# One token group's attention steps one piece sooner, the third group's picking moved, and most clock fillers of the last tail taken out

**Trace summary.** How to read it: one execution, slowest core, us unless ns; L and a number is a source line. 1 busy time by engine, 2 the same in 40 slices (tenths; PEclk the granted TensorE clock), 3 DMA queues, 4 the chain that set the end, 5 groups by cost and what they waited for, 6 DMA issues and landing times.

```text
span 373.8 us, 5772 instructions; the slowest of 8 cores (367.8 to 373.8 us)
## 1 busy us (share of the span) xinstructions
PE 307.4 (82%) x2183; PEld 215.5 (58%) x2183; DVE 222.2 (59%) x476; ACT 146.9 (39%) x412; POOL 17.6 (5%) x32
## 2 busy tenths in 40 slices
PE   0443856887796899999988789999999899989987
PEld 0000012232232226669977777588988778979987
DVE  0355879878878881525776744873887583235122
ACT  2000002420521341326645235935686346337553
POOL 2000000000000000003000200240000002000000
PEclk9999599896999599899999899999999989999999
DMA  7999999999999999952993186000057400003890
GB/s 184 323 342 341 345 344 339 335 327 330 342 344 344 347 319 327 322 186 64 281 346 133 30 231 204 2 0 2 0 174 226 167 0 2 0 2 99 291 270 25
DMA packets 16301, 77.45 MB, mean 207 GB/s; under 512 B 1809, under 2 KB 2321, under 8 KB 15378
## 3 DMA queue, kind: packets, MB, share of 16 engines
q1 hardware_dynamic: 16274, 77.09, 63.0%
HBM read 77.02 MB, written 0.07 MB: 206 GB/s over the span
## 4 chain that ended last, share of the span: by engine, by line
PE 50%; DMA 26%; DVE 14%; ACT 6%; issue 2%; POOL 0%; SPq 0%; DVEq 0%; ACTq 0%
PE banks L179 48%; DMA big<-tok_w 20%; DMA wslot<-ffn 6%; DVE big L257 5%; ACT big L1299 2%; DVE big L1327 1%; DVE stat L298 1%; ACT weights L488 1%; DVE eg L1099 1%; ACT big L1307 1%; POOL big L1273 0%; PE banks L328 0%; SPq L223 0%; DVE xT L311 0%; DVE hN L826 0%
## 5 line engine op out<-in xcount | busy, mean ns | idle before, releaser
L257 DVE TENSOR_TENSOR big<-big,weights 128x1536 f32<-128x1536 f32 (+1 forms) x54 | 90.9, 1698 | 38.0 <-DMA big<-tok_w 37.1
L179 PE MATMUL banks<-big,side 128*32 128x512 f32 (+1 forms) x330 | 68.2, 705 | 46.3 <-DVE big L257 46.3
L179 PE MATMUL banks<-weights 128*128 128x128 f32 (+3 forms) x590 | 80.1, 358 | 0.7 <-ACT weights L488 0.7
L179 PEld LDWEIGHTS banks<-weights 128*128 128x128 f32 (+2 forms) x590 | 56.9, 171 | 30.8 <-issue 25.6
L179 PEld LDWEIGHTS banks<-big,side 128*32 128x32 f32 x330 | 10.2, 117 | 81.8 <-DVE big L257 65.5
L179 PE MATMUL banks<-wslot,hid 128*128 128x128 f32 x324 | 43.3, 278 | 0.9 <-DVE zN L765 0.5
L179 PE MATMUL banks<-xT,wslot 128*128 128x128 f32 x280 | 38.9, 285 | 5.3 <-DMA wslot<-ffn 2.0
L179 PEld LDWEIGHTS banks<-wslot,hid 128*128 128x128 f32 x324 | 39.8, 194 | 1.4 <-DVE hid L751 0.6
L179 PEld LDWEIGHTS banks<-xT,wslot 128*128 128x128 f32 x280 | 35.0, 198 | 7.0 <-DVE hid L751 3.6
L179 PE MATMUL banks<-big 128*128 128x128 f32 (+5 forms) x182 | 28.1, 317 | 0.8 <-DVE big L1022 0.4
L765 DVE SCALAR_TENSOR_TENSOR hN<-banks,gate,hN 128x128 f32<-128x128 f32 x27 | 9.5, 351 | 29.0 <-PE banks L179 29.0
(11 more groups left out here) (365 smaller groups left out, 330.5 us busy)
## 6 DMA issues: line engine op xcount, KB each, us to landing
big<-tok_w SPq DMA_DIRECT2D x51, 768.0 KB, 15.4
wslot<-ffn SPq DMA_DIRECT2D x36, 512.0 KB, 5.6
weights<-pack SPq DMA_DIRECT2D x3, 1193.5 KB, 22.0
wslot<-ffn SPq DMA_DIRECT2D x9, 384.0 KB, 7.8
weights<-pack SPq DMA_DIRECT2D x1, 2934.5 KB, 15.6
weights<-tok_m SPq DMA_DIRECT2D x1, 1728.0 KB, 15.8
weights<-pack SPq DMA_DIRECT2D x1, 1194.0 KB, 10.3
weights<-pack SPq DMA_DIRECT2D x1, 1116.0 KB, 12.1
```

The costliest lines, as they stand in the source:

```text
L179: return nc.tensor.matmul(o, l, r, start=start, stop=stop, skip_group_check=True, **kw)
L257: o.tell(V.tensor_tensor(w, w, m.unsqueeze(2).to_broadcast([128, n, ET, D]), ALU.mult), "tok_masked")
```

**Timings so far.**

| | before |
|---|---|
| time, median of 3 runs | 373.9 us (373.74 to 376.32) |
| time of the profiled execution | 375.61 us |
| its span, slowest core (core 3) | 373.8 us |
| spans of the 8 cores | 367.8 to 373.8 us |
| granted TensorE clock, by core | 0.936 to 0.954 |
| busy: TensorE, weight load, VectorE, ScalarE | 307.4, 215.5, 222.2, 146.9 us |
| DMA | 77.45 MB, mean 207 GB/s |
| shares of the chain of waits | PE 50%, DMA 26%, DVE 14%, ACT 6% |

**Computes.**

```python
def _L0_tok_ref(x, weight, bias, mask):              # x (64, 5000), weight (16, 5000, 128)
    W = weight * mask[None, :, :]
    return jnp.einsum('bg,egp->bep', x, W) + bias[None, :, :]

def _L0_attn_ref(x, ...):
    lin = lambda h, W, b: jnp.einsum('bti,oi->bto', h, W) + b
    ctx_f = softmax(lin(x, W_qf, b_qf) * lin(x, W_kf, b_kf)) * lin(x, W_vf, b_vf)
    Q_t, K_t, V_t = lin(x, W_qt, b_qt), lin(x, W_kt, b_kt), lin(x, W_vt, b_vt)
    scores_t = jnp.einsum('bti,btj->btij', Q_t, K_t)
    return ctx_f + jnp.einsum('btij,btj->bti', softmax(scores_t), V_t)

h = _L0_tok_ref(x, ...)
h = h + _L0_attn_ref(_layernorm(h), ...)
...                                # then an expert layer and three more pairs of layers
```

**Change tried.** Every hidden step from the second on stands one piece sooner, on TensorE and VectorE. The picking of groups 0 and 1 follows piece 9 and not piece 10; that of group 2 leaves the pieces and stands behind the last product of group 3. In the last group's pieces 6 fillers go. The tail behind them had 21 fillers, in groups of 3, 3, 6, 3, 2, 2 and 2; it now has 10: 2 ahead of the step `a0_xt`, the 6 ahead of the scores, and 2 ahead of the last picking.

```diff
--- before.py
+++ after.py
@@ -285,8 +285,6 @@
                 o.tell(last, "tok_used")
                 if g:
                     a0_hidden_pe(pe, o, g - 1, u - first_piece[g])
-                if g == GROUPS - 1 and 9 < u - first_piece[g] < 12:
-                    keep_warm(3, bank(0, 0, 128))
 
 
         def rstd_act(o, var, eps, dst, name):
@@ -409,49 +407,46 @@
         def a0_hidden_pe(pe, o, g, i):
             if i == 0:
                 a0_turn_pe(pe, o, g)
+            elif i == 1:
+                a0_natb_pe(pe)
             elif i == 2:
-                a0_natb_pe(pe)
+                a0_xt_pe(pe, o, g)
             elif i == 3:
-                a0_xt_pe(pe, o, g)
-            elif i == 4:
                 a0_proj_pe(pe, o, g)
-            elif i == 6:
+            elif i == 5:
                 a0_args_pe(pe, o, g, 0)
                 a0_args_pe(pe, o, g, 1)
-            elif i == 7:
+            elif i == 6:
                 a0_args_pe(pe, o, g, 2)
                 a0_weigh_pe(pe, o, g, 0)
-            elif i == 8:
+            elif i == 7:
                 a0_args_pe(pe, o, g, 3)
                 a0_weigh_pe(pe, o, g, 1)
-            elif i == 9:
+            elif i == 8:
                 a0_weigh_pe(pe, o, g, 2)
                 a0_weigh_pe(pe, o, g, 3)
-            elif i == 10:
+            elif i == 9 and g < GROUPS - 2:
                 a0_pick_pe(pe, o, g)
 
         def a0_pe(pe, o):
             g = GROUPS - 1
-            keep_warm(3, bank(0, 0, 128))
+            a0_pick_pe(pe, o, g - 1)
             a0_turn_pe(pe, o, g)
             a0_natb_pe(pe)
             mm(bank(5, 0, 384), ones1[:, :], natb[:, 256:640], True, False)
+            keep_warm(2, bank(0, 0, 128))
             a0_xt_pe(pe, o, g)
-            keep_warm(3, bank(0, 0, 128))
             a0_proj_pe(pe, o, g)
             pe.wait_ge(*done("a0_xall", GROUPS))
             o.tell(mm(bank(5, 0, 384), xT[:, :], W("a0_nat", 256, 640), False, True), "a0_f")
             keep_warm(6, bank(4, 0, 128))
             a0_args_pe(pe, o, g, 0)
             a0_args_pe(pe, o, g, 1)
-            keep_warm(3, bank(4, 0, 128))
             a0_args_pe(pe, o, g, 2)
             a0_weigh_pe(pe, o, g, 0)
             a0_args_pe(pe, o, g, 3)
             a0_weigh_pe(pe, o, g, 1)
-            keep_warm(2, bank(4, 0, 128))
             a0_weigh_pe(pe, o, g, 2)
-            keep_warm(2, bank(4, 0, 128))
             a0_weigh_pe(pe, o, g, 3)
             keep_warm(2, bank(4, 0, 128))
             a0_pick_pe(pe, o, g)
@@ -522,11 +517,11 @@
                                    ALU.mult), "a0_mask")
 
         def a0_hidden_dve(dve, o, g, i):
-            if i == 2:
+            if i == 1:
                 a0_h_dve(dve, o, g)
-            elif i == 3:
+            elif i == 2:
                 a0_xn_dve(dve, o, g)
-            elif i == 5:
+            elif i == 4:
                 a0_q_dve(dve, o, g)
 
         def a0_dve(dve, o):
```

**Outcome.** Faster: a run takes 1.3% less time than it did.

The changed kernel takes 370.13 us (median of 4 runs, 369.48 to 371.3) against 374.19 us for the kernel before (4 runs, 373.74 to 376.32). The ratio is 0.987, with a 95% interval of 0.9834 to 0.9906: 4.1 us less, within the predicted range. The profiled execution took 369.94 us; its spans are 362.1 to 368.1 us by core, where before they were 367.8 to 373.8. All ratios here come from undisturbed executions alone, so they can differ a little from the quotient of two medians.

What follows compares the result with a forecast made beforehand. The stream bounds the last group's masks, but TensorE's queue behind them sets the end. Gains of 3.4 (3.9 less 0.5), 0.8 and 1.5 us sum to 5.7, less 1.0 for the clock: 4.7 us, so 369.2 us, range 366.5 to 372.6.

Steps and rivals of the forecast that it cites:

- The backlog: Last group's pieces: steps and fillers in TensorE's queue ahead of the last products; copy of sums 3.9 us sooner.
- 0.5 us given back by the picking behind the last product: Before the turn: picking takes 1.1 us against the copy's 0.60 us, which leaves 3.4 us of the backlog's gain.
- 2.3 us from the tail's fillers: Exposed tail: 3 fillers gone ahead of the projection save 0.8 us, 7 between scores and last picking 1.5 us.
- 1.0 us lost to the clock: Tail: with 17 fewer fillers the clock probably falls to 0.50 again or for longer; 1.0 us taken off.
- The tail shifts, and all behind it with it: After the tail: everything later shifts with it, so the gain of 4.7 us should reach the end.
- The route by which the time would have been 375 us: Last pieces through weighing: TensorE idles, stays at 0.50, 10 us become 16 or more; slower by over 1%: 0.06.

Runs made afterwards that it cites:

- the two variants with the shift that ran beside it: The changed kernel with the tail's fillers put back, ratio 0.9946 to the kernel before, and with the third group's picking back in the pieces, ratio 0.9897.

**Why the prediction was right, and where its sum was not.**

The forecast was 369.2 us, 4.7 us less than before; the measured 370.13 us is 4.1 us less (ratio 0.987, 0.9834 to 0.9906), and both kernels run and traced a second time (the second pair) gave 0.9909 (0.9874 to 0.9943). The main cause is the one forecast: before, TensorE still had earlier attention steps and fillers to work off when the last mask was done, and the last products stood behind them in its queue; now it has almost nothing left there. The last sums could be copied 4.65 us after the last mask before (mean of the 8 cores; 4.27 us in the second pair) and 0.62 us after it now (1.23 us). That is 4.0 and 3.0 us of the 5.0 and 3.4 us by which the way from the last mask to the reciprocal behind the last picking became shorter in the traces. The clock does not explain it: in the second pair TensorE stood at 0.50 for about as long among the pieces (6.0 us per core before, 6.4 after; in the first pair 6.4 and 4.3).

- **The backlog, forecast at 3.9 us: 1.6 for the six fillers among the last pieces, 1.1 for the third group's picking, 1.2 for the steps that stand one piece sooner.** Right in size: 4.0 and 3.0 us. With the six fillers taken out alone the backlog fell by 1.6 us, with the picking moved alone by 1.55 us (each with a standard error of some 0.5 us, so the picking may well be worth its 1.1). With the steps moved one piece sooner alone it was 2.45 us, some 2 us less, but against traces from other sets of runs, whose stream ended 2.7 us earlier. The three do not add up: their sum is over 5 us, and no core of any kernel came under 0.54 us, of which the last product takes 0.4. The failed part of this step is that I added the 1.2 us of the shift as its own. With the shift undone and the rest of the change kept, the backlog was 1.25 us, 0.6 to 0.7 us more than in the two variants with the shift that ran beside it. The ratio to the kernel before was 0.9896 then, and 0.9897 with the picking put back among the pieces: neither can be told from that of the whole change (0.987 and 0.9909, in other sets of runs).
- **0.5 us given back by the picking behind the last product.** It did not happen. The picking's 1.04 us begin 0.23 us before the 0.60 us copy and end about when the turn can start. With the clock up, the way from the copy to the first exponential took 9.30 us with the picking there and 9.29 to 9.30 us with it back among the pieces.
- **2.3 us from the tail's fillers (0.8 ahead of the projection, 1.5 behind the scores).** This is the term that missed: 0.1 and 0.5 us, and that only with the clock up. In such cores the way from the copy to the first exponential went from 9.42 to 9.30 us, and from there to the reciprocal from 8.65 to 8.16. Ahead of the projection 3 fillers went, but 2 came in one step sooner (4 records, 0.71 us), which the sum had not counted. In the mean of the cores the part from the exponential to the reciprocal was 8.48 and 8.89 us after, against 8.65 before: the clock now falls there in some cores and takes back about what was saved. The third exponential waited 0.77 us before and 0.77 us after: the fillers ahead of its scores had run while TensorE waited for the first exponential, and the 0.77 us belong to the scores themselves: from their first matmul, 0.14 us behind the end of the first exponential, to the third exponential 1.8 us pass in both kernels (156.85 to 158.67 us before, 151.87 to 153.70 us after). I had read a wait for TensorE as a wait for the fillers in its queue. The same fillers do cost 1.5 us once the picking has been moved and they are left in, as the changed kernel with the tail's fillers put back showed (ratio 0.9946 to the kernel before), because three of them then push the turn out by 0.9 us.
- **1.0 us lost to the clock.** On balance it was neither lost nor won clearly. Against the same way with the clock up, the clock cost 1.2 and 1.05 us per core before and 0.8 and 1.25 us after, in the mean of the cores. It fell in the tail of 13 of 16 cores before and of 10 of 16 after, but not in the same places: in the projection in 13 and 6, behind the first exponential in 0 and 4. Over all ten traces, a fall behind the first exponential came in 8 of 32 cores of the kernels without the 7 fillers between the scores and the last weighing, and in 0 of 48 with them. That these fillers hold the clock there is likely but not shown, as no run changed them alone. The Trainium skill ("TensorE: Matmul & The Clock Gate", "What's actually happening") says that "the default state is throttled, and activity releases the throttle", and that the number of matmuls that run at the lower clock from a kernel's start on differs between runs of one kernel. The traces show such a difference in the middle of a kernel: the changed one has the fall in the projection, behind the first exponential, or not at all, by core. Of the first they show this much: before, in the slowest core, every stretch of 1 us from 138 to 148 us was 0.99 or 1.00 busy, then came a wait of 0.44 us, and at 148.9 us the clock was at 0.50; in the changed kernel core 1 had the stretch before its fall 0.57 busy, and core 2, 0.57 busy in the stretch at the same place of its program, did not fall.
- **The tail shifts, and all behind it with it.** Right: from the reciprocal to the end of the span the mean core took 207.4 us before and 207.0 us after (206.9 and 206.2 in the second pair).

So 4.7 us came about as 3.9 us about right (its parts overlap), 1.7 us too much for the tail, 0.5 and 1.0 us of losses that did not occur on balance. That the total is so near is partly luck, because these cancel. The route by which the time would have been 375 us, TensorE at 0.50 through the whole tail, did not come up in any core of either kernel: the longest fall there was about 7 us, and cost its core 2.5 us.

That the steps' matmuls hold up the products behind them fits what the Trainium skill states ("TensorE: Matmul & The Clock Gate", "Step-by-step: what each phase is for"): weight loads may be pulled ahead, while the matmuls themselves stay in program order. The trace of the kernel before agrees: the products of the last pieces, ready at 139.96 us in the slowest core, ended at 144.8 us.

**What to carry to other kernels.**

When a stream feeds a chain through an in-order engine, look at the distance between the last piece's arrival and its last use: everything that stands ahead of it in that queue and is not needed by it costs its whole length there, and fillers cost as real work does (six of them about 1.6 us here). Several cuts into the same backlog overlap and stop at the bound behind it, so price them together, not one by one. Compare them in one set of runs, with the clock of every core beside them: here a part of what two of the cuts gained alone was a clock that fell in fewer cores. And a wait that "PE" ended is no proof that the filler in PE's queue caused it: look at when the filler ran, and whether the engine would otherwise have stood waiting for the very result that the next step needs.

**What the runs showed of the hardware.**

The clock's fall is not bound to a place in the program. In one kernel, on one chip, at one time, it falls in some cores during the projection (1.4 us more for the 9.3 us from the copy to the first exponential), in others behind that exponential (0.9 to 2.5 us more), and in others not at all, with the same instructions. Yet it is not free of the program: behind that exponential it fell in 8 of 32 cores without the 7 fillers between scores and last weighing and in 0 of 48 with them, and in the projection in 13 of 16 cores of the kernel before, but in 3 of 16 where only the steps had been moved one piece sooner or only the six fillers among the last pieces taken out. Single cores' tails scatter by up to 2.5 us for it (4.0 us in one core of the kernel with the picking put back, which stayed at 0.50 for 10 us), and this, with a stream that ended 2.7 us later in one set of runs than in the others, is more than most of the parts tested here are worth. Distances inside one core, by contrast, repeat to 0.02 us in the changed kernel where the clock stays up: 9.30 us from the copy to the first exponential in 10 of its 16 cores.
